# A post-norm decoder layer on one core: two norms finished on VectorE, the second attention's first queries projected earlier

## The chip, the cores and the metric

The kernel runs on one core of a Trainium2 chip. The metric is the device time of one execution in microseconds (us). Inputs come from HBM, and the result goes back there.

## The reference

The layer works on x of 64 sequences x 64 positions x 128 features and a context of the same shape. Cut to what matters:

```python
x = layernorm(x + attn(x))               # 16 heads of 8, no mask, no bias
x = layernorm(x + xattn(x, ctx))         # queries from x, keys and values from ctx
x = layernorm(x + moe(x))
# xattn: q = rope(x @ q_w.T + q_b) * 8**-0.5; k = rope(ctx @ k_w.T + k_b); v = ctx @ v_w.T + v_b
#        softmax over the positions up to the query's own; then @ o_w.T + o_b
# moe:   softmax router over 8 experts, the best 2 added with their probabilities,
#        plus a gated shared expert; h = silu(x @ w1[e]); y = h @ w2[e]
```

## The kernel before, in words

The 4096 tokens are cut into 8 groups of 512 (`NG`), each of 4 tiles of 128 (`TILES`). A unit is one attention of one group: A0 to A7 are the first attention, B0 to B7 the second. `UNITS` sets their order: A0, A1, A2, B0, A3, B1, A4 and so on, and `SLOT` gives each its number. The program of each engine is a loop over slots (`slot(s)`), written out by hand; within a slot the engines take up to five units at different stages: `u` = unit(s) has its transposed scores, exponentials, context, output projection and residual; `v` = unit(s+1) its scores and their maxima; `w` = unit(s+2) its query and key projections; `after` = unit(s+3) its input split; and `before` = unit(s-1), whose norm is done, is turned (transposed). So slot 1 has u = A1, v = A2, w = B0, before = A0, and slot 2 has u = A2, v = B0, w = A3, before = A1. Slots run from -2 to 18; slots -2 to 3 are still filling up, since the experts of B0 start in slot 4.

Precision is kept by splitting: a float32 value is written as a high and a low float16 part. ScalarE writes the high part, VectorE (unit A, and turned rows) or GpSimd (unit B, and inputs) the low part as value minus high part, and TensorE adds three products (L557 to L559 for 512 tokens, L566 to L568 for values). Queries and keys go through `scratch` in HBM: `spill` writes the split parts, and `stack_rows` and `stack_blocks` read them back in the layouts `q_rows`, `k_rows`, `q_block`, `k_block`, from which `half_scores` (L622) makes the scores. The buffers of B first hold unit A1, the `GUEST`; GpSimd then clears rows 64 to 127 of `k_block` in slot 0 and of `q_block` in slot 1 (`clear`, L475, 3.51 us each), and VectorE copies the causal mask into rows 0 to 63 (`masks_in`, `place_masks`, L1256; six copies, three in each of slots 1 and 2).

The order of the work around the change, within a slot:
- TensorE: project w's first part (queries of an A, keys of a B); then for each tile t: transposed scores of u (`t_scores`), at t = 2 the contexts of tiles 0 and 1 (`context`, L676 and L686), scores of v, at t = 1 or 3 the turn of before (`turn`, L612), at t = 2 the query projection of a B (`project_part(w, 1)`); then contexts 2 and 3, the turn of the maxima (L647), `spread_sums` (L695), a value projection, `out_project` (L707). The scores, the key projections and B's query projections share three PSUM banks in turn (`vector_banks`): each waits until VectorE has emptied what stood in its bank three uses before.
- VectorE: low part or rotation (`rotate`, L1082) of w's first part, then per tile the maxima of v (L1102) with the low part of the turned rows (L1161) and the rotation of B's queries between them; then `inverse_sums`: reciprocal L1109, cast to `inv_hi` L1111, `inv_lo` L1113; `normalise` (L1118); `add_residual` (L1153) with the statistics of the norm (L1133, L1136); behind the first of these, in slot 0, `sum_out_bias` (L1316).
- GpSimd: `rope_sum_and_lo` for B's keys, `input_lo`, `add_out_bias`, `rope_sum_and_lo` for B's queries (L443 the sum, L447 the low part), the clearing, and last `norm_rows`: variance plus eps (L452), power -0.5 (L454), subtraction of the mean (L457), product (L461). For the one norm in `ROWS_BY_VECTOR` VectorE does the last two in one (L1125, four instructions, one a tile), behind its statistics.
- ScalarE: high parts (L862, L869, L856, L971), exponentials (L939), and between slots 1 and 2 the high parts of the expert weights (`weight_hi`, L1045, and L1058), to which VectorE adds the low parts (L1310, L1339).
- SyncE issues nearly all transfers, in a written order, and waits at each for what it needs.

## Time and profile before

| | us |
|---|---|
| median of 3 runs | 436.03 (435.68 to 437.44) |
| the profiled execution | 434.46 |
| its span, from the first to the last instruction | 432.4 |
| TensorE, VectorE, ScalarE, GpSimd busy | 374.7, 329.9, 222.6, 177.6 |
| mean granted TensorE clock | 0.975 of 2.4 GHz |

A granted clock of 1.00 is 2.4 GHz, of 0.50 is 1.2 GHz. In the rows, L with a number is a line of the kernel; a row of a timeline gives the start, the time spent, the engine, the line and operation, what is written from what, the number of instructions, and in brackets the idle time of the engine ahead of it with what ended it. PE is TensorE's matmuls, PEld its weight loads, DVE VectorE, ACT ScalarE, POOL GpSimd, SPq the transfer queue of SyncE. In the source order the slots begin about here, by the first projection of w: slot 0 at 26.3, slot 1 at 46.9, slot 2 at 72.4, slot 3 at 91.6, slot 4 at 111.6 us.

### The profile page before, as it was taken

Reading aid. Unit: us, or ns where it says so; the run is one execution under the profiler, and the core shown is the slowest. Engines: PE = TensorE matmul, PEld = TensorE weight load, DVE = VectorE, ACT = ScalarE, POOL = GpSimd, SP = SyncE. Lnnn points to the kernel's source line nnn. Section 1 sums busy time; section 2 is a strip of 40 time slices with the busy share of each in tenths; the row PEclk is TensorE's granted clock in tenths of the full one; section 3 lists DMA queues with packets and bytes.
Section 4 is the critical chain, followed back from the end, with each engine's and each line's share of the span. In section 5 each row is a group of like instructions: output and inputs, shape, how many; then the busy total and the mean of one; then the engine's idle time right before and its main releaser. Section 6 shows DMA issues by size and latency. Waiting matters only on the chain.

```text
span 432.4 us, 15862 instructions
## 1 busy us (share of the span) xinstructions
PE 374.7 (87%) x6628; PEld 278.8 (64%) x6628; DVE 329.9 (76%) x940; ACT 222.6 (51%) x400; POOL 177.6 (41%) x167
## 2 busy tenths in 40 slices
PE   3477796777879999999999999999989999898892
PEld 1136564555567677867776777777667788575672
DVE  5566665976549769886988698878897698397975
ACT  3224336434444757555755676564535575624430
POOL 8944467426312714181427234544535150221221
PEclk9999879999889999999999999999999999999997
DMA  6677636733853277427741673348231804000001
GB/s 197 221 213 233 210 129 137 208 102 111 132 180 99 81 141 202 125 67 139 193 126 62 150 147 97 118 117 131 93 85 50 174 14 92 4 2 0 26 1 49
DMA packets 26583, 50.34 MB, mean 116 GB/s; under 512 B 3984, under 2 KB 17296, under 8 KB 24976
## 3 DMA queue, kind: packets, MB, share of 16 engines
q1 hardware_dynamic: 26304, 48.90, 43.3%
q8 instruction: 52, 0.85, 0.9%
q10 hardware_dynamic: 208, 0.43, 0.4%
q14 instruction: 19, 0.16, 0.1%
HBM read 34.37 MB, written 14.68 MB: 113 GB/s over the span
## 4 chain that ended last, share of the span: by engine, by line
PE 52%; DVE 33%; issue 6%; POOL 3%; ACT 3%; DMA 2%; SPq 1%; POOLq 0%; DVEq 0%; ACTq 0%
PE bank L622 10%; PE bank L739 9%; DVE moe L1224 7%; PE bank L676 7%; PE bank L686 6%; PE bank L707 5%; PE bank L557 4%; DVE inv_den L1109 3%; PE bank L559 3%; PE bank L558 3%; DVE neg_maxB L1102 3%; DVE stats L1133 2%; PE bank L612 2%; DVE roped L1082 2%; DVE neg_maxA L1102 1%
## 5 line engine op out<-in xcount | busy, mean ns | idle before, releaser
L939 ACT ACTIVATE probs<-bank 128x512 f32<-128x512 f32 x128 | 69.6, 597 | 59.5 <-PE bank L622 58.3
L1224 DVE SCALAR_TENSOR_TENSOR moe<-bank,gate,moe 128x128 f32<-128x128 f32 x256 | 71.8, 343 | 12.8 <-PE bank L739 11.8
L739 PEld LDWEIGHTS bank<-w,act_h 128*128 128x128 f32 x576 | 72.1, 191 | 12.2 <-ACT act_h L959 5.6
L959 ACT ACTIVATE act_h<-bank 128x512 f32<-128x512 f32 x72 | 41.9, 593 | 72.6 <-PE bank L559 72.1
L739 PE MATMUL bank<-w,act_h 128*128 128x128 f32 x576 | 75.5, 279 | 3.5 <-ACT act_h L959 3.3
L1102 DVE TENSOR_REDUCE neg_maxA<-bank 128x8 f16<-128x512 f32 x64 | 40.4, 684 | 16.8 <-PE bank L622 16.8
L1102 DVE TENSOR_REDUCE neg_maxB<-bank 128x8 f16<-128x512 f32 x64 | 40.4, 688 | 2.1 <-PE bank L622 2.1
L686 PE MATMUL bank<-probs,den_ones 128*32 128x128 f32 x1024 | 41.2, 280 | 0.0
L707 PE MATMUL bank<-wo,ctx_s 128*64 128x128 f32 x512 | 33.2, 285 | 1.9 <-DVE ctx_s L1118 1.9
L557 PE MATMUL bank<-x2t,w 128*128 128x512 f16 x84 | 33.0, 392 | 2.1 <-ACT v_blockA L882 1.4
L452 POOL TENSOR_TENSOR veps<-mean_varB,eps 128x4 f32<-128x4 f32 x8 | 1.6, 201 | 77.1 <-DVE mean_varB L1136 77.1
L558 PE MATMUL bank<-x2t,w 128*128 128x512 f16 x84 | 32.9, 391 | 0.0
L559 PE MATMUL bank<-x2t,w 128*128 128x512 f16 x84 | 32.9, 391 | 0.0
L952 ACT ACT_TABLE_LOAD x25 | 32.1, 1283 | 0.4
L707 PEld LDWEIGHTS bank<-wo,ctx_s 128*64 128x64 f32 x512 | 29.3, 143 | 4.3 <-DVE ctx_s L1118 2.7
L452 POOL TENSOR_TENSOR veps<-mean_varA,eps 128x4 f32<-128x4 f32 x8 | 1.6, 200 | 71.5 <-DVE mean_varA L1136 71.5
L622 PE MATMUL bank<-k_blockB,q_rowsB 128*64 128x128 f16 (+1 forms) x544 | 25.7, 229 | 5.9 <-DVE neg_maxB L1102 3.8
L686 PEld LDWEIGHTS bank<-probs,den_ones 128*32 128x32 f32 x1024 | 26.8, 113 | 0.1
L622 PE MATMUL bank<-k_blockA,q_rowsA 128*64 128x256 f16 x224 | 21.5, 299 | 5.9 <-DMA k_blockA<-scratch_kA 4.0
L622 PE MATMUL bank<-q_blockB,k_rowsB 128*64 128x128 f16 (+1 forms) x544 | 25.4, 227 | 0.9 <-ACT probs L939 0.5
L443 POOL TENSOR_TENSOR rope_sum<-roped 128x512 f32<-128x512 f32 x16 | 21.3, 1330 | 11.3 <-DVE roped L1082 11.2
L622 PEld LDWEIGHTS bank<-k_blockB,q_rowsB 128*64 128x64 f16 x544 | 19.5, 112 | 9.5 <-DVE neg_maxB L1102 5.9
(172 smaller groups left out, 800.0 us busy)
## 6 DMA issues: line engine op xcount, KB each, us to landing
k_blockB<-scratch_kB SPq DMA_DIRECT2D x16, 192.0 KB
q_rowsB<-scratch_qB SPq DMA_DIRECT2D x8, 384.0 KB
q_blockB<-scratch_qB SPq DMA_DIRECT2D x16, 192.0 KB
k_rowsB<-scratch_kB SPq DMA_DIRECT2D x8, 384.0 KB
q_rowsA<-scratch_qA SPq DMA_DIRECT2D x7, 384.0 KB
k_blockA<-scratch_kA SPq DMA_DIRECT2D x28, 96.0 KB
k_rowsA<-scratch_kA SPq DMA_DIRECT2D x7, 384.0 KB
q_blockA<-scratch_qA SPq DMA_DIRECT2D x24, 96.0 KB
```

What stands on the lines that cost most here:

```text
L557: pe.matmul(dst, weights16[:, 0, slot, :], moving16[:, 0, :], start=True, stop=False)
L558: pe.matmul(dst, weights16[:, 0, slot, :], moving16[:, 1, :], start=False, stop=False)
L559: return pe.matmul(dst, weights16[:, 1, slot, :], moving16[:, 0, :], start=False, stop=True)
L622: mm = pe.matmul(dst[64 * b:64 * b + 64, gg * width:gg * width + width], rows[:, g, lo:lo + 64], blocks[:, :, g, lo:lo + 64], start=True, ...
L686: md = pe.matmul(y_bank[32 * c:32 * c + 32, 0:2 * S], den_ones[:, 2 * t + x, :], heads[:, c, x], start=(t == 0 and x == 0), stop=(t == TIL ...
L707: mm = pe.matmul(y_bank[64 * b:64 * b + 64, t * P:(t + 1) * P], ctx_s[:, t, i, :], wo[:, first + 2 * i + b, :], start=(i == 0), stop=(i == ...
L739: mm = pe.matmul(to[:, t * P:(t + 1) * P], source[:, t * P:(t + 1) * P], w2[:, e, :], start=True, stop=True)
L939: act.activation(probs[:, (TILES * s + t) % RING, half * 512:half * 512 + 512], place["t", a, n, t, half][:, :], ACT.Exp, scale=SCALE)\
L952: act.activation(warm[:, at:at + 1], half_neg[:, 0:1], function).then_inc(warm_written, 1)
L959: act.activation(act_h[:, index % 4, :], place["h", n, e][:, :], ACT.Silu, scale=1 / W_SCALE).then_inc(silu_ready, 1)
L1102: dve.tensor_reduce(neg_max[a][:, t, :].rearrange("p (r g) -> p g r", r=n_r)[:, n_g * half:n_g * half + n_g, :], place["scores", a, n, t, ...
L1224: ins = dve.scalar_tensor_tensor(out=moe[:, n % 2, t, :], in0=place["expert", n, e][:, t * P:(t + 1) * P], scalar=gate[:, n % 2, t, column ...
```

## The change

- `ROWS_BY_VECTOR` takes in the norms of A0 and B0: GpSimd stops behind the power, and VectorE waits for it and does mean and scale in four instructions, ahead of all that follows it.
- `QUERIES_FIRST` names B0. In slot 1 its query projection moves ahead of contexts 0 and 1 on TensorE, the rotation ahead of the maxima of tile 2 on VectorE, the high part into tile 2 on ScalarE, and sum and low part ahead of the input's low part and the bias on GpSimd. The clearing of `q_block` waits for the bias as well.
- The mask copies move out of the tile loops: two each behind `normalise` in slots 0, 1 and 2.
- The expert weights' high parts move to slot 2, behind the maxima; the low parts to slot 3, behind `normalise`.
- The identity has a semaphore of its own, so that the first weight conversion and the first projection wait for the weights alone.

```diff
--- before.py
+++ after.py
@@ -84,7 +84,7 @@
-ROWS_BY_VECTOR = (("C", NG - 1),)
+ROWS_BY_VECTOR = (("A", 0), ("B", 0), ("C", NG - 1))
@@ -100,6 +100,8 @@
 FIRST_SLOT, LAST_SLOT = -2, NU + 2
+QUERIES_FIRST = (("B", 0),)
@@ -243,6 +245,7 @@
         zeroed, cleared, masked = {"A": sem("zeroedA")}, sem("cleared"), sem("masked")
+        ident_in = sem("ident_in")
         warm_written, ident_ready = sem("warm_written"), sem("ident_ready")
@@ -408,7 +411,7 @@
             sp.dma_start(raw_b[:, 0:W_QB], weights[:, 0:W_QB]).then_inc(first_in, 16)
-            sp.dma_start(ident[:], c_ident).then_inc(first_in, 16)
+            sp.dma_start(ident[:], c_ident).then_inc(ident_in, 16)
             sp.dma_start(masks[:], c_masks).then_inc(loaded, 16)
@@ -480,11 +483,15 @@
                     rope_sum_and_lo(w[1], "k", 1)
+                queries_first = w in QUERIES_FIRST
+                if queries_first:
+                    rope_sum_and_lo(w[1], "q", 2)
                 if after:
                     add_out_bias(before[1])
-                if w and w[0] == "B":
+                if w and w[0] == "B" and not queries_first:
                     rope_sum_and_lo(w[1], "q", 2)
@@ -495,6 +502,7 @@
                     pool.wait_ge(split_ready["B"], 2)
+                    pool.wait_ge(biased, 1)
                     pool.wait_ge(t_written["A"], 16)
@@ -605,6 +613,8 @@
+                if (a, n) == ("A", 0):
+                    pe.wait_ge(ident_in, 16)
                 pe.wait_ge(normed[a], n + 1)
@@ -793,6 +803,8 @@
+                        if t == 2 and w in QUERIES_FIRST:
+                            project_part(w, 1)
                         if t == 2:
@@ -806,7 +818,7 @@
                         turn(*before)
-                    if w and w[0] == "B" and t == 2:
+                    if w and w[0] == "B" and t == 2 and w not in QUERIES_FIRST:
                         project_part(w, 1)
@@ -830,7 +842,7 @@
-            pe.wait_ge(first_in, 32)
+            pe.wait_ge(first_in, 16)
             pe.wait_ge(w_split, 1)
@@ -997,6 +1009,9 @@
+            def weight_hi(raw, first, last):
+                act.activation(w16[:, 0, first:last, :], raw, ACT.Copy, scale=W_SCALE).then_inc(w_hi_ready, 1)
             def slot(s):
@@ -1016,9 +1031,11 @@
                         input_hi(*after)
+                    if t == 2 and w in QUERIES_FIRST:
+                        roped_hi(w[1], "q", 2)
                     if t == 3 and w in KEYS_BY_SCALAR:
                         send_key_blocks(*w)
-                if w and w[0] == "B":
+                if w and w[0] == "B" and w not in QUERIES_FIRST:
                     roped_hi(w[1], "q", 2)
@@ -1030,6 +1047,11 @@
                     send_maxima(*v)
+                if s == 2:
+                    act.wait_ge(experts_in, 48)
+                    act.activation(rw16[:, 0, :], rw[:], ACT.Copy, scale=W_SCALE).then_inc(w_hi_ready, 1)
+                if s == 2:
+                    weight_hi(raw_1, W_1, NW16)
                 silus(s, 0)
@@ -1041,10 +1063,7 @@
-            def weight_hi(raw, first, last):
-                act.activation(w16[:, 0, first:last, :], raw, ACT.Copy, scale=W_SCALE).then_inc(w_hi_ready, 1)
-            act.wait_ge(first_in, 32)
+            act.wait_ge(first_in, 16)
             weight_hi(raw_b[:, W_QA:W_QB], W_QA, W_QB)
@@ -1052,11 +1071,7 @@
             slot(0)
-            slot(1)
-            act.wait_ge(experts_in, 48)
-            weight_hi(raw_1, W_1, NW16)
-            act.activation(rw16[:, 0, :], rw[:], ACT.Copy, scale=W_SCALE).then_inc(w_hi_ready, 1)
-            for s in range(2, LAST_SLOT + 1):
+            for s in range(1, LAST_SLOT + 1):
                 slot(s)
@@ -1257,17 +1272,24 @@
-            def masks_in(s, part):
+            def masks_in(s):
+                if s == 0:
+                    dve.wait_ge(scores_written["A"], 16)
+                    place_masks(q_rows["B"][0:S].rearrange("p c (b s) -> p (c b) s", s=S), 0)
+                if s in (0, 1):
+                    place_masks(k_block["B"][0:S, s].rearrange("p x (b s) -> p (x b) s", s=S), 1)
                 if s == 1:
-                    dve.wait_ge(scores_written["A"], 16)
-                    rows, blocks, kind = q_rows["B"], k_block["B"], 1
-                else:
                     dve.wait_ge(t_written["A"], 16)
-                    rows, blocks, kind = k_rows["B"], q_block["B"], 2
-                if part == 0:
-                    place_masks(rows[0:S].rearrange("p c (b s) -> p (c b) s", s=S), 0)
-                else:
-                    place_masks(blocks[0:S, part - 1].rearrange("p x (b s) -> p (x b) s", s=S), kind)
+                    place_masks(k_rows["B"][0:S].rearrange("p c (b s) -> p (c b) s", s=S), 0)
+                if s == 2:
+                    for x in range(2):
+                        place_masks(q_block["B"][0:S, x].rearrange("p x (b s) -> p (x b) s", s=S), 2)
+            def weight_lo(raw, first, last):
+                dve.scalar_tensor_tensor(out=w16[:, 1, first:last, :], in0=raw, scalar=W_SCALE,
+                                         in1=w16[:, 0, first:last, :], op0=ALU.mult, op1=ALU.subtract)\
+                   .then_inc(w_split, 1)
@@ -1278,16 +1300,16 @@
                         router_logits(before[1])
+                    if t == 2 and w in QUERIES_FIRST:
+                        low_part(w, 1)
                     if v:
                         turned_lo(*before)
-                    if t == 2 and w and w[0] == "B":
+                    if w and w[0] == "B" and t == 2 and w not in QUERIES_FIRST:
                         low_part(w, 1)
-                    if s in (1, 2) and t < 3:
-                        masks_in(s, t)
                     if t == 1 and finished is not None:
@@ -1297,6 +1319,12 @@
                     normalise(*u)
+                masks_in(s)
+                if s == 3:
+                    dve.wait_ge(w_hi_ready, 4)
+                    weight_lo(raw_1, W_1, NW16)
+                    dve.scalar_tensor_tensor(out=rw16[:, 1, :], in0=rw[:], scalar=W_SCALE, in1=rw16[:, 0, :],
+                                             op0=ALU.mult, op1=ALU.subtract).then_inc(w_split, 1)
                 add_experts(s, 1)
@@ -1306,11 +1334,6 @@
-            def weight_lo(raw, first, last):
-                dve.scalar_tensor_tensor(out=w16[:, 1, first:last, :], in0=raw, scalar=W_SCALE,
-                                         in1=w16[:, 0, first:last, :], op0=ALU.mult, op1=ALU.subtract)\
-                   .then_inc(w_split, 1)
             def sum_out_bias():
@@ -1323,7 +1346,7 @@
             slot(-2)
-            dve.wait_ge(first_in, 32)
+            dve.wait_ge(ident_in, 16)
             dve.tensor_copy(ident16[:], ident[:]).then_inc(ident_ready, 1)
@@ -1333,12 +1356,7 @@
             slot(0)
-            slot(1)
-            dve.wait_ge(w_hi_ready, 4)
-            weight_lo(raw_1, W_1, NW16)
-            dve.scalar_tensor_tensor(out=rw16[:, 1, :], in0=rw[:], scalar=W_SCALE, in1=rw16[:, 0, :],
-                                     op0=ALU.mult, op1=ALU.subtract).then_inc(w_split, 1)
-            for s in range(2, LAST_SLOT + 1):
+            for s in range(1, LAST_SLOT + 1):
                 slot(s)
```

## Rows read from the trace of the kernel before

**Rows 1.** The page: the chain that ended last, shares of the span by engine.

```profile
PE 52%; DVE 33%; issue 6%; POOL 3%; ACT 3%; DMA 2%; SPq 1%; POOLq 0%; DVEq 0%; ACTq 0%
```

**Rows 2.** Windows: us, busy us (instructions) by engine, PEclk, DMA share, GB/s.

```profile
43.00:72.40 29.40, 23.11 (x383) 16.99 (x380) 18.73 (x40) 11.04 (x21) 16.95 (x11) 0.84 0.53 160
72.40:91.60 19.20, 14.36 (x354) 10.89 (x354) 15.11 (x20) 9.94 (x18) 7.95 (x6) 1.00 0.66 156
...
140.00:380.00 240.00, 231.42 (x4481) 176.08 (x4480) 195.48 (x594) 146.97 (x265) 94.83 (x99) 1.00 0.45 108
```

**Rows 3.** Start: chain (start, us, what); transfers (count, KB each, median us to landing).

```profile
1.63 2.74 DMA ident<-in_c_ident
...
roped<-in_weights SPq DMA_DIRECT2D x1, 192.0 KB, 2.7
```

**Rows 4.** Timeline of the first half of slot 1, VectorE, GpSimd, TensorE.

```profile
48.22 0.38 DVE L1136 BATCH_NORM_AGGREGATE mean_varA<-stats 128x2 f32<-128x6 f32 x4
...
48.69 1.40 DVE L1082 SCALAR_TENSOR_TENSOR roped<-bank,bias_s,rows 128x512 f32<-128x512 f32 x2
...
51.19 2.12 POOL L461 TENSOR_TENSOR resA<-resA,rstdA 128x512 f32<-128x512 f32 x1
51.20 1.21 DVE L1256 COPY q_rowsB<-masks 64x4096 f16<-64x4096 f16 x1
...
53.36 1.12 PE L612 MATMUL bank<-ident,resA 128*128 128x128 f32 x4 [2.21 <-POOL resA L461]
...
55.13 0.69 DVE L1161 TENSOR_TENSOR x1t<-bank,x1t 128x512 f16<-128x512 f32 x1 [1.53 <-ACT x1t L971]
...
55.40 1.08 PE L676 MATMUL bank<-probs,v_blockA 128*32 128x64 f32 x32
```

**Rows 5.** Timeline of the end, VectorE: the last norm's finish.

```profile
428.79 1.11 DVE L1125 TENSOR_SCALAR moe<-moe,mean_varC,rstdC 128x128 f32<-128x128 f32 x4 [1.40 <-POOL rstdC L454]
```

**Rows 6.** Timeline of the second half of slot 1.

```profile
57.93 1.15 POOL L437 TENSOR_TENSOR xt<-xt 128x512 f16<-128x512 f32 x1
...
59.05 1.26 POOL L470 TENSOR_TENSOR x1b<-resA,v_bias 128x512 f32<-128x512 f32 x1
...
59.67 0.39 PE L557 MATMUL bank<-x1t,w 128*128 128x512 f16 x1
...
62.25 2.18 POOL L443 TENSOR_TENSOR rope_sum<-roped 128x512 f32<-128x512 f32 x1 [1.95 <-DVE roped L1082]
...
64.42 0.94 DVE L1109 RECIPROCAL inv_den<-bank 128x128 f32<-128x128 f32 x1
...
66.48 3.51 POOL L475 MEMSET q_blockB<- 64x4096 uint32 x1
...
68.31 1.97 PE L707 MATMUL bank<-wo,ctx_s 128*64 128x128 f32 x32 [0.18 <-DVE ctx_s L1118]
```

**Rows 7.** Timeline of the end of slot 0.

```profile
37.77 3.51 POOL L475 MEMSET k_blockB<- 64x4096 uint32 x1 [1.21 <-PE bank L622]
...
40.58 0.78 DVE L1111 CAST inv_hi<-inv_den 128x128 f16<-128x128 f32 x1
...
43.58 2.95 PE L707 MATMUL bank<-wo,ctx_s 128*64 128x128 f32 x32
```

**Rows 8.** Windows of TensorE: us, busy us (instructions), PEclk, DMA share, GB/s.

```profile
52.50:58.85 6.35, 5.49 (x108) 0.50 0.60 226
```

**Rows 9.** Timeline of slot 2, VectorE, and the weight load behind the inverse sums.

```profile
73.73 1.49 DVE L1310 SCALAR_TENSOR_TENSOR w<-act_h,w 128x1280 f16<-128x1280 f32 x1 [1.39 <-ACT rw L1058]
75.14 1.01 DVE L1339 SCALAR_TENSOR_TENSOR rw<-rw 128x9 f16<-128x9 f32 x1
...
80.79 1.85 DVE L1256 COPY q_blockB<-masks 64x4096 f16<-64x4096 f16 x1
...
88.27 0.10 PEld L695 LDWEIGHTS bank<-inv_hi,spread 128*128 128x128 f16 x1 [1.16 <-DVE inv_lo L1113]
```

**Rows 10.** Timeline of slot 4, the turn of B0.

```profile
117.39 0.66 PE L612 MATMUL bank<-ident,x 128*128 128x128 f32 x4 [0.49 <-POOL x L461]
```

## The prediction

> **What bounds the kernel now.** I read the chain that ended last, then the busy times by stretch, then the timelines of the stretches in which TensorE is not full. The chain is half TensorE and a third VectorE [rows 1]. From 140 to 380 us TensorE is busy for 231.4 of 240 us [rows 2]: there nothing that the change does can gain, and microseconds won or lost before 140 reach the end unchanged, as long as nothing after 380 depends on them. All that the diff moves lies before 140. Slot 1 (43 to 72.4) has TensorE busy for 23.1 of 29.4 us at a mean granted clock of 0.84, slot 2 (72.4 to 91.6) for 14.4 of 19.2 us, with VectorE busy for 15.1 [rows 2]. So slot 1 waits for chains of several engines, and slot 2 for VectorE.
>
> **The start.** ScalarE began its first weight conversion at 4.39, when the identity had landed: issued at 1.63, on its way for 2.74 us [rows 3]. The weights it really needs were issued one issue (0.4 to 0.5 us) earlier and take 2.7 us [rows 3]. The new semaphore takes the identity out of that wait: at most 0.45 us, at least nothing if the queues only pass on later data. I take -0.3, as the first spills must share the DMA engines with the rest of the constants. Nobody waits longer: the transposes that need the identity come at 53 us.
>
> **Norm of A0 on VectorE.** Before, the aggregation ended at 48.60; GpSimd's product, the last of its four steps, began at 51.19 and took 2.12 us because it ran beside a mask copy; TensorE's turn of A0 came at 53.36, having waited 2.21 us [rows 4]. On VectorE the finish is four instructions of 1.11 us together, begun after a wait of 1.40 us from the aggregation [rows 5]. So the norm is there at 48.60 + 1.40 + 1.11 = 51.1, 2.2 us earlier. But VectorE no longer goes on at 48.51: behind the wait stand the bias sum, the rotation of B0's keys (1.40 us, begun at 48.69) and the maxima. The rotation moves to 51.4 to 52.8, and TensorE, before it may turn A0, has to write the scores of tiles 0 and 1 of A2 into banks that the bias sum, the rotation and the first maximum empty. The last of these is ready at about 53.5, so the turn comes at about 54.0 to 54.9 against 53.36. The gain of 2.2 us becomes a loss of 0.6 to 1.5 us.
>
> **Masks and weights.** Six mask copies of 1.21 us (one 1.85) [rows 4, 9] leave the maxima loops. Two go behind slot 0's context scaling, where VectorE waits for the output projection, which takes 2.95 us there [rows 7]: 2.42 us fit in, free. Two go behind that of slots 1 and 2 each, where the projection takes 1.97 us [rows 6] and the wait some 2.07, so the residual comes 0.35 us late. In slot 1 that is hidden (what follows on VectorE waits for ScalarE's split); in slot 2 the next key rotation follows directly: +0.4. The expert weights' low parts (1.49 and 1.01 us) [rows 9] move to the like wait of slot 3, and ScalarE's high parts, 1.5 us, to slot 2 behind the maxima, where ScalarE waits.
>
> **Slot 2.** VectorE loses 1.49 + 1.01 + 1.21 + 1.85 + 1.21 = 6.8 us of work [rows 4, 9]. TensorE was idle for 19.2 - 14.4 = 4.8 us there [rows 2]; of this the wait for the inverse sums (1.16 us on the weight loader) [rows 9] and 0.4 us before the output projection stay. So the saving is bounded by 4.8 - 1.5 = 3.3 us; below, by 2.4 us, the two weight conversions that stood as a block before the first maximum. VectorE then has 8.3 us of work left in 16, so the upper bound is nearest: -3.3.
>
> **Queries first.** Call P the start of B0's query projection, 59.67 before [rows 6]. It now stands ahead of contexts 0 and 1, but it needs A0 turned and split: turn end at 55.2, then ScalarE and VectorE 1.4 us, P is about 56.9. TensorE waits there, with both contexts behind it. They took 3.65 us before, as the clock was at half (1.2 GHz) from 52.5 to 58.85 [rows 4, 8]; if the clock is back they take 1.85. The queries go to scratch some 3 us earlier. That itself wins nothing in this trace: slot 2's first B0 scores ran without a wait for the transfer. It keeps the transfer from becoming next late.
>
> The reorder has a side effect on one small instruction. GpSimd's train is now: query sum, query low part, input low part, bias, and then the 3.51 us clearing of q_block. Before, the clearing began at 66.48 = P + 6.8, with 0.9 us lost in the query sum (2.18 us beside a mask copy) and 0.35 us behind the maxima [rows 6]. Without these, but with the input part (1.15) and the bias (1.26) [rows 6] now behind the queries: P + 5.55 + 2.4 = P + 7.95. VectorE's reciprocal began at 64.42 = P + 4.75 and took 0.94 [rows 6]; with contexts 0 and 1 (1.85) and the scores of tile 2 (0.45) now behind P it begins at P + 7.05 and ends at P + 8.0. So the cast of the inverse wants to start 0.05 us after the clearing has begun. In slot 0 the clearing of k_block ran from 37.77 to 41.28, and the cast, asked for at 40.58, ended at 41.36: 0.78 us instead of 0.23 [rows 7]. A cast that comes late waits for the clearing's end.
>
> The Trainium skill, page "SBUF — State Buffer", section "Who interferes with whom", says this as a rule: a VectorE cast in a 2-port mode and a GpSimd instruction exclude each other, and the one that issues first holds the port for its whole length. By it the price here would be up to the whole 3.5 us and decided by order alone; the trace of slot 0 agrees.
>
> If it is blocked: P + 7.95 + 3.51 = 68.4, the cast's end and the low part give 68.8, against 66.8 before: +2.0. TensorE is then idle for over 4 us, and its output projection of 32 matmuls runs at half clock as in slot 0, 2.95 us against 1.97 [rows 6, 7]: +1.0. Together +3.0 for slot 1. If it is not blocked, the low part is there at P + 8.55 = 65.45: -1.3. I take the block: the tie is a little in its favour at full clock, and any delay of TensorE (half clock in the contexts) only adds to it.
>
> **Norm of B0.** In slot 4 TensorE's turn of B0 waited only 0.49 us for GpSimd [rows 10]. The norm on VectorE is at most that much of a gain, and puts 1.40 + 1.11 = 2.5 us [rows 5] ahead of the split and the maxima on which the banks of the next scores depend. VectorE had some 0.9 us idle there. Between -0.5 and +1.6; I take +0.7, as slot 4 has waits of TensorE behind the turn that can absorb half of it.
>
> **Sum.** -0.3 (start) + 3.0 (slot 1) - 3.3 (slot 2) + 0.4 (masks before slot 3) + 0.7 (B0) = +0.5 us. The profiled execution took 434.46 us, with a span of 432.4; the median of the runs is 436.03, 1.6 above it. I put the difference on the median: 436.5. From 434.5 to 438.5 if only sizes are off.
>
> **Rivals.**
> - The cast wins the race with the clearing. For it: the margin is 0.05 us, and the wait on the bias that is added before the clearing leaves a gap between two GpSimd instructions. Against: every stall of TensorE between P and the reciprocal. Then slot 1 gives -1.3 in place of +3.0: -3.8 in all, 432.2.
> - Slower: half clock during the query projection and contexts 0 and 1. TensorE is idle from 49.0 to 51.6 (VectorE waits for the norm) and again before P, so the low clock that lasted 6.35 us before [rows 8] may begin as early and last to 60. Six products cost 1.3 us and the contexts 1.8 us more than I counted, 3.1 us, of which up to 0.6 is hidden, since the clearing, fixed to P's own products, ends before the cast is ready: +2.5, 439.0. It decides as soon as the low clock reaches past P + 1.5.
> - Slot 2 is not shortened, because something else is late there (B0's query transfer of 384 KB, in a stretch of full DMA engines): the 3.3 us stay, 439.8. Against: those scores started without a wait, and they are written no earlier than the queries are.
>
> **Chances.** Blocked cast 0.50, cast first 0.33, low clock 0.12, slot 2 not shortened 0.05. A measurement of this kernel tells 0.5% (2.2 us) from no change: faster means under 433.9, slower over 438.2. The second case gives nearly all of "faster", 0.36 with a small share of the first; the two last and the first's upper end give 0.15 for slower. The range takes in the second case with a little below it, and the first two slower ones up to about their centre: 431.0 to 439.5.
>
> **What would show it.** Start: ScalarE's first conversion at about 4.0. A0: four VectorE instructions at about 50 to 51, key rotation at 51.4 or later, turn after 53.9. Queries: projection at 56 to 58. Race: a cast of inv_hi in slot 1 of 3 us or more (block) or of 0.23 to 0.4 us. Slot 2: from its first projection to its reciprocal 11 us instead of 14.2. B0: turn 0.5 to 1.5 us later behind the residual. I am wrong if the turn of A0 comes earlier than before, or if time changes behind 140 us.

## The result, and the profile after

The changed kernel took 432.58 us in the median of 22 runs (428.35 to 437.42), the kernel before 435.38 in 22 runs taken beside them (431.86 to 437.84). The ratio is 0.9928, with a 95% interval from 0.9899 to 0.9957: faster by 0.7%, or 3.1 us. Here and below the ratios and intervals leave out executions more than 1.5% above the fastest of the same kernel, while medians and ranges are of all, so the two medians lie 2.8 us apart. The forecast was 436.5 us and "no change" as the likeliest; the range held the time, and the first rival (the cast wins the race, 432.2 us) is what happened in the profiled execution.

The profiled execution after took 428.35 us, with a span of 426.3, at a mean granted clock of 0.964 (before: 434.46, 432.4, 0.975). First the chain of the page, as [rows 1], then the windows, as [rows 2] (us, busy us and instructions of PE, PEld, DVE, ACT and POOL, PEclk, DMA share, GB/s):

```profile
PE 54%; DVE 32%; issue 6%; ACT 3%; DMA 2%; POOL 2%; SPq 1%; POOLq 0%; DVEq 0%; ACTq 0%
```

```profile
43.00:72.40 29.40, 22.67 (x412) 16.51 (x414) 22.96 (x48) 12.91 (x24) 12.86 (x11) 0.94 0.61 173
72.40:91.60 19.20, 16.15 (x432) 12.63 (x432) 15.35 (x31) 10.35 (x19) 8.00 (x10) 1.00 0.59 172
140.00:380.00 240.00, 231.28 (x4372) 176.92 (x4369) 197.03 (x614) 144.33 (x260) 89.95 (x96) 1.00 0.44 107
```

The stretch 140 to 380 is as full as before (231.28 against 231.42 us), so nothing was won there. The same wall-clock windows hold more work than before, because the work arrives earlier. A marker that belongs to the work itself says where: the start of the reciprocal (L1109 before, L1124 after) in each slot.

| reciprocal of | slot 0 | slot 1 | slot 2 | slot 3 | slot 4 | last |
|---|---|---|---|---|---|---|
| before | 39.59 | 64.42 | 86.69 | 104.36 | 128.63 | 376.93 |
| after | 39.45 | 62.36 | 80.84 | 98.52 | 121.45 | 369.34 |
| after is earlier by | 0.14 | 2.06 | 5.85 | 5.84 | 7.18 | 7.59 |

Of the 7.6 us here, 6.1 are left at the end of the span; over all runs the gain is only 3.1. So these two executions are not a typical pair, and the experiments show part of the reason. The stretches to explain are slots 0 to 1 (the inverse sums of slot 1) and slots 1 to 2 (22.27 before, 18.48 us after).

The timeline of slot 1 after, VectorE, GpSimd and TensorE, in the order of [rows 4] and [rows 6] (start, us, engine, line and operation, idle time ahead with its releaser):

```profile
46.83 0.38 DVE L1151 BATCH_NORM_AGGREGATE mean_varA<-stats 128x2 f32<-128x6 f32 x4
...
48.69 1.11 DVE L1140 TENSOR_SCALAR resA<-resA,mean_varA,rstdA 128x128 f32<-128x128 f32 x4 [1.48 <-POOL rstdA L457]
...
49.92 1.40 DVE L1097 SCALAR_TENSOR_TENSOR roped<-bank,bias_s,rows 128x512 f32<-128x512 f32 x2
...
50.15 0.41 PE L632 MATMUL bank<-k_blockA,q_rowsA 128*64 128x256 f16 x4 [2.60 <-DVE v_bias L1339]
...
52.99 1.09 PE L622 MATMUL bank<-ident,resA 128*128 128x128 f32 x4
...
55.48 0.39 PE L565 MATMUL bank<-x1t,w 128*128 128x512 f16 x1 [0.85 <-DVE x1t L1176]
...
56.88 0.65 PE L686 MATMUL bank<-probs,v_blockA 128*32 128x64 f32 x32
...
62.14 1.26 POOL L473 TENSOR_TENSOR x1b<-resA,v_bias 128x512 f32<-128x512 f32 x1
62.36 0.96 DVE L1124 RECIPROCAL inv_den<-bank 128x128 f32<-128x128 f32 x1 [0.64 <-PE bank L696]
63.36 0.23 DVE L1126 CAST inv_hi<-inv_den 128x128 f16<-128x128 f32 x1
63.60 3.51 POOL L478 MEMSET q_blockB<- 64x4096 uint32 x1 [0.21 <-POOL x1b L473]
63.62 0.29 DVE L1128 TENSOR_TENSOR inv_lo<-inv_den,inv_hi 128x128 f16<-128x128 f32 x1
...
65.30 2.89 DVE L1271 COPY k_blockB<-masks 64x4096 f16<-64x4096 f16 x1
...
65.44 1.97 PE L717 MATMUL bank<-wo,ctx_s 128*64 128x128 f32 x32 [0.18 <-DVE ctx_s L1133]
```

VectorE finishes the norm at 49.80, and TensorE pays for it with 2.60 us in which it waits for the bias sum (`v_bias`) that is queued behind the norm. The query projection starts at 55.48 (P). The cast runs from 63.36 to 63.59, and the clearing starts at 63.60: the cast went first.

The low clock, as [rows 8], lay earlier and was shorter (TensorE: us, busy us, PEclk, DMA share, GB/s). At half clock here is only a stretch ahead of P, some 3.4 us of it, against 6.8 us in the kernel before:

```profile
50.00:54.00 4.00, 3.69 (x28) 0.57 0.98 349
54.00:58.85 4.85, 4.00 (x113) 1.00 0.36 122
```

The rest of what was forecast: the first conversion, as [rows 3]; slot 0's end, as [rows 7]; slot 2, as [rows 9]; and B0, as [rows 5] and [rows 10] (timeline, single rows of ScalarE, VectorE, TensorE):

```profile
3.86 0.52 ACT L1013 ACTIVATE w<-roped 128x384 f16<-128x384 f32 x1 [1.85 <-DMA roped<-in_weights]
...
40.45 0.78 DVE L1126 CAST inv_hi<-inv_den 128x128 f16<-128x128 f32 x1
...
43.09 1.97 PE L717 MATMUL bank<-wo,ctx_s 128*64 128x128 f32 x32 [0.18 <-DVE ctx_s L1133]
...
69.57 0.38 PE L565 MATMUL bank<-xt,w 128*128 128x512 f16 x1 [1.39 <-ACT v_blockB L894]
...
80.84 0.96 DVE L1124 RECIPROCAL inv_den<-bank 128x128 f32<-128x128 f32 x1 [1.10 <-PE bank L696]
...
83.78 2.34 DVE L1271 COPY q_blockB<-masks 64x4096 f16<-64x4096 f16 x2
86.05 0.67 DVE L1168 TENSOR_TENSOR resA<-bank,xn 128x512 f32<-128x512 f32 x1
...
102.29 1.48 DVE L1290 SCALAR_TENSOR_TENSOR w<-act_h,w 128x1280 f16<-128x1280 f32 x1
...
109.22 1.11 DVE L1140 TENSOR_SCALAR x<-resB,mean_varB,rstdB 128x128 f32<-128x128 f32 x4 [1.41 <-POOL rstdB L457]
...
112.53 0.66 PE L622 MATMUL bank<-ident,x 128*128 128x128 f32 x4
...
117.03 0.17 PE L575 MATMUL bank<-rw,x2t 128*128 128x9 f16 x1 [1.19 <-issue]
```

### The profile page after: what moved, and what is told of

Same layout as the page of the kernel before. It is cut to its first block, busy times and chain, and to the rows that moved or that the text cites. A ratio compares the mean times of both kernels' runs of the same rounds, so it can differ in the third digit from the quotient of the medians.

```text
span 426.3 us, 15865 instructions
## 1 busy us (share of the span) xinstructions
PE 370.1 (87%) x6628; PEld 276.8 (65%) x6628; DVE 327.6 (77%) x948; ACT 222.9 (52%) x400; POOL 168.4 (40%) x163
## 4 chain that ended last, share of the span: by engine, by line
PE 54%; DVE 32%; issue 6%; ACT 3%; DMA 2%; POOL 2%; SPq 1%; POOLq 0%; DVEq 0%; ACTq 0%
PE bank L632 11%; PE bank L749 9%; PE bank L686 7%; DVE moe L1239 7%; PE bank L696 6%; PE bank L565 4%; PE bank L717 4%; DVE inv_den L1124 3%; PE bank L567 3%; PE bank L566 3%; DVE stats L1148 2%; PE bank L622 2%; DVE neg_maxB L1117 2%; DVE roped L1097 2%; DVE inv_lo L1128 1%
## 5 line engine op out<-in xcount | busy, mean ns | idle before, releaser
L749 PEld LDWEIGHTS bank<-w,act_h 128*128 128x128 f32 x576 | 73.1, 193 | 12.2 <-ACT act_h L971 5.6
L749 PE MATMUL bank<-w,act_h 128*128 128x128 f32 x576 | 76.4, 281 | 3.5 <-ACT act_h L971 3.3
L696 PE MATMUL bank<-probs,den_ones 128*32 128x128 f32 x1024 | 39.9, 273 | 0.0
L446 POOL TENSOR_TENSOR rope_sum<-roped 128x512 f32<-128x512 f32 x16 | 20.4, 1274 | 13.3 <-DVE roped L1097 13.3
```

The costliest lines, as they stand in the source:

```text
L696: md = pe.matmul(y_bank[32 * c:32 * c + 32, 0:2 * S], den_ones[:, 2 * t + x, :], heads[:, c, x], start=(t == 0 and x == 0), stop=(t == TIL ...
L749: mm = pe.matmul(to[:, t * P:(t + 1) * P], source[:, t * P:(t + 1) * P], w2[:, e, :], start=True, stop=True)
```

## The experiments

The theory after this result: the masks and weights that leave VectorE's way in slots 1 and 2 give the gain; A0's norm on VectorE costs time; the queries first bring nothing of their own; and the cast had been expected to lose a race that it won. Each kernel was timed beside the kernel before on the same chip; ratios are to that, with 95% intervals. A kernel differs from the changed kernel in the named part alone, except where said. Two kernels whose ratios are less than 0.4% apart can't be told from each other by their times.

### The parts named in the change, undone one by one

```diff
-QUERIES_FIRST = (("B", 0),)
+QUERIES_FIRST = ()
```

> The changed kernel with the query projection of B0 back in its old place; norms, masks, weights and identity as changed. Theory: queries first is worth what GpSimd's train shows. Behind contexts 0 and 1 the projection starts later and the clearing of q_block begins later than in the changed kernel (63.6), but the inverse cast then meets the query's low part, as it did before: low part of the inverse 1 to 2 us later in slot 1, the kernel 1 to 2 us slower than the changed one, so 0.5 to 0.9% faster than before. Rival (the queries' place wins nothing, because slot 2 never waited for their transfer): as fast as the changed kernel, within 0.5 us, and slot 1's reciprocal at the same time.

Measured: 0.9936 (0.9906 to 0.9966), within the interval of the changed kernel; the times can't decide between 0.5 and 1 us. The trace does: the projection comes at 58.26, behind the contexts, the reciprocal at 62.76, and the cast is held by the query's low part for less than 0.2 us (0.39 instead of 0.23), so the low part of the inverse is ready at 64.47, where the changed kernel has 63.91 in one execution and 64.74 to 65.15 in others. The 1 to 2 us of the theory are not there.

```diff
-ROWS_BY_VECTOR = (("A", 0), ("B", 0), ("C", NG - 1))
+ROWS_BY_VECTOR = (("C", NG - 1),)
```

> The changed kernel with all four steps of the norms of A0 and B0 on GpSimd again. Theory of the prediction: the norms on VectorE cost 0.6 to 1.5 us in slot 1 and 0.7 us in slot 4, so this kernel is 1 to 2 us faster than the changed one (1.0 to 1.2% faster than before); the turn of A0 comes at about 52 us, and the turn of B0 at least 0.5 us sooner behind its residual. Rival (what VectorE gives back early on the norm outweighs what it delays): 1 us or more slower than the changed kernel.

Measured: 0.9879 (0.9834 to 0.9923), the lowest so far: without the two norms on VectorE the kernel is some 0.5% faster than with them, as forecast, though the intervals overlap. The turn of A0 came at 52.29.

Both edits together:

> Only masks, weights and identity changed; queries and norms as before. Theory: slot 2 is shorter by the 3 us that masks and weights free on VectorE, whatever the two named edits do: from slot 1's reciprocal to slot 2's in 18.5 to 19.5 us against 22.3, and 0.6 to 0.9% faster than before. Rival (the gain is that of the two named edits): within 0.3% of before.

Measured: 0.9893 (0.9859 to 0.9927). Again below the changed kernel, and with or without the queries first it makes no difference that can be told. From slot 1's reciprocal to slot 2's it is 20.12 us, not the 18.5 to 19.5 expected: slot 1 has another order there (its reciprocal comes at 60.18, with B0's queries behind the contexts), so this distance compares only kernels with the same order. From slot 2's first projection to its reciprocal it is 11.00 us, against 11.27 in the changed kernel and 14.25 before, and there the theory holds.

Then one of the two norms alone on VectorE: `(("A", 0), ("C", NG - 1))` and `(("B", 0), ("C", NG - 1))`.

> The changed kernel with only A0's norm (not B0's) finished on VectorE. If A0's norm is what costs: as fast as the changed kernel within 0.3%, about 0.8% faster than before, reciprocal of slot 1 at 62 to 63 us. If B0's norm is what costs: about 1.2% faster than before.

Measured: 0.9929 (0.989 to 0.9967), the changed kernel's ratio. The reciprocal came at 65.13, not at 62 to 63; the section on the race shows why.

> The changed kernel with only B0's norm (not A0's) finished on VectorE. If A0's norm is what costs (1.1 us by the reciprocal of slot 1, 62.4 against 61.2 without the norms): about 1.1% faster than before. If B0's costs as much (1.0 us at its turn, unless TensorE's later gap takes it up): about 0.9% faster. Reciprocal of slot 1 at 61.2; from the residual of B0 to its turn 6.7 us with the norm on VectorE against 5.6 without.

Measured: 0.9894 (0.9849 to 0.9939), the ratio without either; one of its six executions took 717.84 us, for which the record has no reason. From the residual of B0 to its turn it is 6.74 us here and 5.68 in the kernel with A0's norm alone, so B0's norm delays its turn by 1.1 us, which the times don't show. So the cost is A0's, as far as the ratios go: no single pair of them is clear, but on each of the three chips each kernel with A0's norm on GpSimd has a lower median than each with it on VectorE and the masks moved, by 0.1 to 3.4 us. The timelines size it. From the start of A0's aggregation to P it is 8.65 us in the changed kernel (46.83 to 55.48), and 6.15 and 6.14 in the two kernels whose A0 is finished by GpSimd. In the one without vector norms:

```profile
48.17 0.38 DVE L1151 BATCH_NORM_AGGREGATE mean_varA<-stats 128x2 f32<-128x6 f32 x4
...
51.15 1.04 POOL L464 TENSOR_TENSOR resA<-resA,rstdA 128x512 f32<-128x512 f32 x1
...
52.29 0.63 PE L622 MATMUL bank<-ident,resA 128*128 128x128 f32 x4 [1.18 <-issue]
...
54.32 0.39 PE L565 MATMUL bank<-x1t,w 128*128 128x512 f16 x1 [0.85 <-DVE x1t L1176]
```

GpSimd's product now takes 1.04 us, not the 2.12 of [rows 4]: the mask copy beside it is gone. The norm is ready at 52.2, 4.0 us after the aggregation began, VectorE's at 3.0; but the turn follows at 4.1 and not at 6.2 as in the changed kernel, because VectorE empties the score banks meanwhile. The clock has a part in it: in the changed kernel the scores ahead of the turn run at half clock (0.57 from 50 to 54 us), here at full. At the reciprocal of slot 2 less of the 2.5 us is left: 79.74 to 80.35 in the three kernels with the queries first and A0's norm on GpSimd, 80.84 to 82.19 in the four executions of the changed kernel that won the race below. Moving the masks had already removed the reason to move the norm.

### The moves beside them

Weights converted between slots 1 and 2 again, all else as changed:

> The changed kernel with the expert weights' conversion back between slots 1 and 2. Theory (the conversion stands ahead of slot 2's maxima and TensorE's banks wait for those): from slot 1's reciprocal to slot 2's 20.5 to 21.5 us instead of 18.5, the kernel 2.0 to 2.5 us slower than the changed one, 0.2 to 0.3% faster than before. Rival (slot 2 has enough slack once the masks are gone): within 1 us of the changed kernel.

Measured: 0.9898 (0.9858 to 0.9938), and 19.05 us between the two reciprocals. Undoing the weights costs nothing that can be told, as the rival said; my 2 to 2.5 us fell.

Masks in the tile loops of slots 1 and 2 again, all else as changed:

> The changed kernel with the six mask copies back in the tile loops of slots 1 and 2. Theory: three copies (3.6 to 4.3 us) return to VectorE's loop in slot 2, of which slot 2 shows 1 to 2.5 us, and GpSimd's query sum in slot 1 takes 2.2 us again beside a copy, so the clearing begins later and the cast more surely first; 1 to 3 us slower than the changed kernel, 0.0 to 0.5% faster than before. Rival (the copies at the slots' ends cost as much): within 0.5 us of the changed kernel.

Measured: 0.9951 (0.9915 to 0.9986). That is the 1 us above the changed kernel that the theory had as its least, but the intervals overlap, and the rival is not excluded by the times.

Only the two norms and the queries first, with masks, weights and identity as before:

> The kernel before with only the two norms on VectorE and B0's queries first; masks, weights and identity as before. Theory that the two parts named in the change cost time and the moves beside them give it: ratio to before 0.997 to 1.006. Rival, they carry the gain: 0.993 to 0.995.

Measured: 0.9999 (0.9964 to 1.0035). The parts that give the change its name bring nothing together; the whole gain comes from what was moved beside them. The distance from slot 1's reciprocal to slot 2's shows how it divides, one execution each:

| | slot 1 to slot 2, us |
|---|---|
| before | 22.27 |
| norms and queries only | 22.55 |
| plus weights moved (masks old) | 20.63 |
| plus masks moved (weights old) | 19.05 |
| both moved (changed kernel) | 18.48 |

Alone the weights give 1.9 us and the masks 3.5, together 4.1. Of the masks' 3.5 us, 1.1 lie ahead of slot 2: with the masks old the cast of slot 1 is held by the bias addition (1.34 us instead of 0.23). Within slot 2, from its first projection to its reciprocal, the weights give 1.9, the masks 2.4 and both 3.0 of 14.25 us. TensorE's waits for the maxima there say why the two don't add: 3.15 us with neither moved, 1.05 with the weights moved, 1.25 with the masks moved, and 0.16 with both. Once one is moved, little is left for the other, and undoing the weights alone was not seen.

### The race of the cast with the clearing

The clearing ahead of the input's bias, so that it starts 1.2 us earlier:

```diff
+                if s == 1:
...
+                    clear(q_block["B"][S:P], cleared)
+                    pool.wait_ge(cleared, QUERIES_AGAIN)
                 if before and before[0] == "A":
                     add_out_bias(before[1])
...
-                    clear(q_block["B"][S:P], cleared)
-                    pool.wait_ge(cleared, QUERIES_AGAIN)
```

> The changed kernel with the clearing of q_block one instruction earlier on GpSimd, ahead of the bias addition, so that it begins at about 62.3 us, before VectorE asks for the cast at 63.4. Theory (a clearing that has begun holds the cast till its end): the cast ends at about 65.9 instead of 63.6, the spread of the sums comes 2.2 us later, and the kernel is 1.5 to 3.5 us slower than the changed one, the larger figure if TensorE's clock falls to half for the output projection. Rival (the cast passes beside a clearing, only instructions with reads delay it): the cast takes 0.23 us, or only ends with the bias.

Measured: 0.9978 (0.9946 to 1.0009), 0.5% or 2.2 us above the changed kernel, as the theory had it. Timeline of its slot 1, VectorE, GpSimd, TensorE's weight loads and matmuls:

```profile
63.30 0.96 DVE L1124 RECIPROCAL inv_den<-bank 128x128 f32<-128x128 f32 x1 [0.64 <-PE bank L696]
63.34 3.51 POOL L478 MEMSET q_blockB<- 64x4096 uint32 x1 [0.21 <-POOL xt L440]
64.29 2.63 DVE L1126 CAST inv_hi<-inv_den 128x128 f16<-128x128 f32 x1
66.92 1.26 POOL L473 TENSOR_TENSOR x1b<-resA,v_bias 128x512 f32<-128x512 f32 x1
66.96 1.37 DVE L1128 TENSOR_TENSOR inv_lo<-inv_den,inv_hi 128x128 f16<-128x128 f32 x1
68.38 0.10 PEld L705 LDWEIGHTS bank<-inv_hi,spread 128*128 128x128 f16 x1 [5.13 <-DVE inv_lo L1128]
...
70.63 3.08 PE L717 MATMUL bank<-wo,ctx_s 128*64 128x128 f32 x32
```

All of the blocked case is here: the cast lasts until the clearing's end (63.34 + 3.51 = 66.85), TensorE's weight loads wait 5.13 us, and its output projection runs at half clock, 3.08 us instead of 1.97. The low part is then held once more, by the bias addition, which is not so with a clearing beside it (0.29 us at 63.62 in the changed kernel). The Trainium skill, page "SBUF — State Buffer", section "Who interferes with whom", has both halves of this: a cast with a 2-port mode and GpSimd exclude each other for a whole instruction, while an operation with two SBUF inputs contends only with a GpSimd instruction that reads. The trace agrees with both: the cast takes 2.63 us beside the clearing, which only writes, and the low part 1.37 us beside the bias addition, which reads, but 0.29 us beside the clearing.

The opposite edit, the clearing behind the low part of the inverse, so that there is no race:

```diff
                     pool.wait_ge(biased, 1)
+                    pool.wait_ge(inv_ready["A"], 4)
                     pool.wait_ge(t_written["A"], 16)
```

> The changed kernel, but the clearing of q_block in slot 1 waits for the low part of the inverse as well, so it can't hold the cast. Theory that the race is open and lost in some of the executions, at some 4 us each: cast 0.23 us, clearing begins behind 64.0, ratio 0.001 to 0.005 under that of the changed kernel, and no single time at the upper end of its spread. Rival, the cast wins nearly always anyway: the same ratio within 0.001. Rival, the clearing that now comes later makes slot 2's mask copies or B0's query rows late: ratio 0.002 to 0.005 above.

Measured: 0.9931 (0.99 to 0.9962), 431.55 us in 12 runs, 429.25 to 434.35. The changed kernel once more, on the same chip:

> The changed kernel once more, unaltered, beside the next three on the same chip. Both theories: ratio to before 0.993, between 0.990 and 0.996. Theory of an open race: in this execution the cast of the inverse in slot 1 is either 0.23 to 0.4 us long (it went into the gap ahead of the clearing) or 3 us and more; its single times spread over some 6 us. Rival, the race is settled for the changed kernel and the long cast of the kernel with A0's norm alone came from B0's norm being on GpSimd: the cast is 0.23 to 0.4 us long again.

Measured: 0.9884 (0.9824 to 0.9944), 433.31 us in 6 runs, 427.65 to 435.02, with a cast of 0.23 us. The ratios of the two overlap widely and the medians lie in the other order, so the 0.001 to 0.005 that the theory gave the added wait was not seen. The changed kernel's ratio rests on only three of its six executions, without the three from 434.77 up. The upper ends say more. With the added wait none of 12 executions is above 434.35, as the theory of the open race had it, and of the changed kernel 3 of these 6 and 8 of the 22 above are. That fits the theory, but kernels whose traces show no long cast have such executions too (435.70 and 436.15 in the one with neither named part).

But the trace of the kernel with A0's norm alone, whose program up to slot 3 is that of the changed kernel, had shown the race lost (VectorE, GpSimd; slot 1):

```profile
64.65 1.28 POOL L473 TENSOR_TENSOR x1b<-resA,v_bias 128x512 f32<-128x512 f32 x1
65.13 0.96 DVE L1124 RECIPROCAL inv_den<-bank 128x128 f32<-128x128 f32 x1 [0.65 <-PE bank L696]
66.12 3.60 DVE L1126 CAST inv_hi<-inv_den 128x128 f16<-128x128 f32 x1
66.13 3.51 POOL L478 MEMSET q_blockB<- 64x4096 uint32 x1 [0.21 <-POOL x1b L473]
```

So three more traced executions of the changed kernel and one of that one:

> The changed kernel, unaltered, one more profiled execution. Open race: the cast of slot 1 is 0.23 to 0.4 us or 3 us and more, and the time follows, about 429 or about 434. Rival, settled race: 0.23 to 0.4 us every time.

> As the look before it. Open race: at least one of the three looks at the changed kernel shows a cast of 3 us or more, with some 4 us from the reciprocal of slot 1 to that of slot 2 above the 18.5 of the won race.

> As the two looks before it: an open race shows a cast of 3 us or more in at least one of the three, a settled race 0.23 to 0.4 us in each.

> The kernel with only A0's norm on VectorE, once more: up to slot 3 its program is that of the changed kernel. Open race: the long cast of its first look needn't come again; won, the reciprocal of slot 2 follows that of slot 1 by 18.5 to 19 us. Rival, the long cast belongs to this kernel: 3 us and more again, and 23 us.

Measured, with the earlier profiles. P is the start of B0's query projection; the clock is that of the 4 us behind P:

| execution | time | P | clock | reciprocal | clearing | cast |
|---|---|---|---|---|---|---|
| changed, first | 428.35 | 55.48 | 1.00 | P + 6.88 | P + 8.12 | 0.23 |
| changed, again | 429.93 | 56.32 | 1.00 | P + 6.88 | P + 8.13 | 0.23 |
| changed, third | 429.93 | 56.73 | 1.00 | P + 6.88 | P + 8.13 | 0.23 |
| changed, fourth | 430.52 | 56.36 | 1.00 | P + 6.88 | P + 8.12 | 0.23 |
| changed, fifth | 435.50 | 56.72 | 0.56 | P + 8.53 | P + 9.39 | 3.46 |
| A0 only, first | 434.94 | 56.73 | 0.60 | P + 8.40 | P + 9.40 | 3.60 |
| A0 only, again | 428.67 | 55.56 | 1.00 | P + 6.88 | P + 8.13 | 0.23 |

At full clock the race is no coin toss; it is won each time by the same margin: the cast follows the reciprocal's start by 1.00 us, the clearing by 1.24. So it is too in the kernel with the weights old, which has the same slot 1 (P + 6.89, P + 8.13, 0.23). In both lost executions TensorE's low clock reaches past P: the reciprocal waits for six projections and two contexts and comes 1.5 to 1.65 us later behind P, the clearing waits only for the projections and comes 1.27 later, and the difference is more than the margin of 0.24. What differs in the clock is not only where it falls but how long it stays low: 3.4 us in each of the six won executions (50.4 to 54.0 in the first, 51.8 to 55.4 in the fourth) and 6.8 us in both lost ones (53.4 to 60.4, and 53.0 to 60.0). Why it is one or the other no run here shows. The execution of the changed kernel that lost it, windows of TensorE (us, busy us, PEclk, DMA share, GB/s) and timeline of VectorE and GpSimd:

```profile
50.00:54.00 4.00, 1.85 (x24) 0.93 0.97 368
54.00:60.00 6.00, 5.59 (x46) 0.50 0.23 78
```

```profile
64.64 1.27 POOL L473 TENSOR_TENSOR x1b<-resA,v_bias 128x512 f32<-128x512 f32 x1
65.25 0.96 DVE L1124 RECIPROCAL inv_den<-bank 128x128 f32<-128x128 f32 x1 [0.64 <-PE bank L696]
66.11 3.51 POOL L478 MEMSET q_blockB<- 64x4096 uint32 x1 [0.21 <-POOL x1b L473]
66.25 3.46 DVE L1126 CAST inv_hi<-inv_den 128x128 f16<-128x128 f32 x1
```

From slot 1's reciprocal to slot 2's it is 23.15 us here and 23.05 in the other lost one, against 18.48 to 18.64 in the four won ones of the changed kernel: in the traces a lost race costs about 4.5 us, and the low clock that brings it about another 1.6 ahead of it. The times give less: the kernel with the clearing ahead of the bias, whose one trace has the block, is 2.0 us (about 0.1 to 4.0, on different chips) above the one with the added wait by their ratios. This cost fits the spread of the 22 runs (14 from 428.35 to 433.49, 8 from 434.58 up, seven of these eight at a mean clock of 0.956 or less; the two lost ones had 0.951 and 0.956), but only the first of the 22 has a trace. How often the race is lost is open; in the traces it is one of five and one of two, and the single execution of the kernel with the weights old won it. The kernel before spreads as widely (431.86 to 437.84), so the spread alone proves nothing.

### Both norms on GpSimd, and the clearing last

Both norms on GpSimd, queries first, masks and weights moved, and the clearing behind the inverse:

> The norms of A0 and B0 stay on GpSimd, B0's queries first, masks and weights as in the changed kernel, and the clearing of q_block waits for the low part of the inverse. Theory that A0's norm on VectorE costs about 0.5% and a lost race some more: ratio to before 0.986 to 0.988, the lowest of all here. Rival, without vector norms the cast came early enough anyway (it went in 0.3 us ahead of the clearing): 0.988, as without the added wait.

Measured: 0.9879 (0.9823 to 0.9935), 430.96 us in 6 runs, the profiled one 426.66. It is as fast as the kernel without vector norms, and no faster: in that kernel the clock was 1.00 for 4 us on both sides of P, and its cast won by the same margin as above (the reciprocal at P + 6.89, the clearing at P + 8.14). The added wait insures against an order that didn't occur there, and its worth is not shown. What probably beats the changed kernel is A0's norm left on GpSimd: the three kernels with the queries first that have it there measure 0.9879 to 0.9894, the changed kernel 0.9928 and, with a wide interval, 0.9884, and the one with the weights old 0.9898. Its advantage stands in the traces and in the medians of each chip; no single ratio shows it.

## Why the prediction was wrong, and where it was right

**The step that failed** is "I take the block". It rested on 0.05 us: cast at P + 8.0, clearing at P + 7.95. The traces give P + 7.88 and P + 8.12, with no scatter over 0.01 us between five executions. Both terms were off by little: the reciprocal came at P + 6.88 instead of P + 7.05, and the clearing 0.17 later, since the wait for the bias puts 0.21 us between two GpSimd instructions. The rival named this gap, but the sum left it out. An error of 0.3 us turned a term of the sum from +3.0 to -1.3 us. The right reading of such a margin was not "a little in its favour" but which event moves the two sides differently. That one stood in the text, "any delay of TensorE (half clock in the contexts) only adds to it", and it decides: the forecast's case is real, at 435.50 and 434.94 us in the two executions that show it. But it is the rarer case in the traces (2 of 8 executions with this slot 1), and its condition is the low clock past P, which I had given 0.12 as a case of its own instead of tying it to the block.

**The rival's sum** was -3.8 us, 432.2; measured -3.1 and 432.58. That it comes so near is in part luck: the won executions in the traces took 428.35 to 430.52 us, the lost one 435.50, and the median of a mix of both lies near a figure that fits neither. Its parts:
- Start, -0.3 forecast. The conversion began 0.53 us earlier (3.86 for 4.39 [rows 3]), a little over the 0.45 I had called the most, the reciprocal of slot 0 only 0.14, and in the other executions of the changed kernel it stood between 39.57 and 40.73: by then nothing of it can be told.
- A0's norm, turn 0.6 to 1.5 us later. From the aggregation to the turn it was 6.16 us (46.83 to 52.99) instead of 5.14 (48.22 to 53.36 [rows 4]): 1.0 later, with the norm itself 2.1 us earlier. The step held, but its reason only in part: TensorE waited for the bias sum, and then its own scores ran at half clock. In absolute time the turn came at 52.99, earlier than "after 53.9", because slot 0's output projection ran at full clock, 1.97 us against 2.95 [rows 7]; my test should have been a distance within the slot. And I compared with the turn before, not with the turn that GpSimd would give once the mask copy beside it is gone. Against that the loss is 2.0 us at the turn and 2.5 at P.
- Slot 1, -1.3. The low part of the inverse was ready at 63.91 instead of 66.78, 2.9 earlier in the first profile; in the three other won executions 64.74 to 65.15, 1.6 to 2.0. The term was too small by 0.3 to 1.6 us: P was taken as 56.9, and it came at 55.5 to 56.7.
- Slot 2, -3.3. From first projection to first projection of the next slot it was 16.25 us instead of 19.2, so -2.95; to the reciprocal 11.3, as forecast. My reason, VectorE's work, held: either move alone gives about two thirds of it or more.
- Masks before slot 3, +0.4. They end as the projection does (83.92 + 1.97 = 85.89; residual at 86.05): under 0.2. In slot 1 one copy took 2.89 us beside the clearing, which I had not counted; what came behind it cost TensorE no wait in slot 2.
- B0's norm, +0.7. From slot 3's reciprocal to the turn of B0 it is 14.01 us instead of 13.03: 1.0 later, as forecast. But among the router's products TensorE then stood for 1.19 us on "issue" instead of 2.57, and the loss was gone (from slot 3's reciprocal to slot 4's 22.93 us instead of 24.27; 24.43 at most in the others); with B0 back on GpSimd the ratio is the same (0.9929 for 0.9928). The gap was there before, and I did not look for it; that it covers B0's delay each time is not shown.

**The chances.** 0.33 was too low for the case into which four of the five traced executions of the changed kernel fall. With a margin of 0.05 us and terms that were estimates to some 0.2 us, half and half would have been the reading, and since the case was worth 4.3 us in my sum, "faster" hung on it alone.

## What to carry to other kernels

When two engines' instructions reach a lock within tenths of a microsecond, don't forecast the winner; find what delays one side alone, price both outcomes, and see whether an order that can't lose costs anything. Before moving work to another engine, ask what slows it where it stands and what queues behind it where it goes: here a mask copy doubled GpSimd's product, and once the copy had been moved, A0's norm was probably better left there. Run the named parts of a change alone as well (1.000 here), since undoing one at a time hides parts that cover for each other.

## What the hardware showed that was not expected

- A cast that the trace starts 0.01 us ahead of a clearing (66.12 and 66.13) still waited for all of it, 3.60 us; one that started 0.24 us ahead (63.36 and 63.60) took 0.23. In the kernel with norms and queries only, a cast asked for as the bias addition began (64.58) waited for it and then went into the 0.22 us gap before the clearing: 1.34 us, over at 65.92, with the clearing at 66.05. The kernel with the masks old shows the same (1.34 us, a gap of 0.21 us). A gap of 0.2 us between two GpSimd instructions was enough to let one cast through.
- The same program gets its low clock in slot 1 at different places and for different lengths in different executions: 3.4 us ahead of P (0.57 from 50 to 54 us in the first profile), or 6.8 us across it (0.50 from 54 to 60 in the one that lost). In the four kernels with A0's norm on GpSimd and the masks moved, where TensorE doesn't stand for 2.6 us ahead of these scores, the clock was 1.00 on both sides of P (one execution each).
- TensorE's "issue" gap among the router's first products in slot 4 was 1.19 us in the first profile and 0.98, 1.49, 1.69 and 2.90 us in others of the same kernel. It isn't a fixed cost, and can swallow a delay ahead of it. What it waits for no run here shows.
